# GpSimd's two-step functions cut in two, and their calls put in another order

### What does this kernel compute?

```python
Q = (q @ Wq + bq).reshape(b, s, H, DH).transpose(0, 2, 1, 3)      # K, V from the context
scores = jnp.einsum('bhqd,bhkd->bhqk', Q, K) / jnp.sqrt(jnp.float32(DH))
scores = scores * mask
attn = jax.nn.softmax(scores, axis=-1)
ctx = jnp.einsum('bhqk,bhkd->bhqd', attn, V)
out = ctx.transpose(0, 2, 1, 3).reshape(b, s, H * DH) @ Wo + bo
x = q + out
return (x - mu) * jax.lax.rsqrt(var + LN_EPS) * gamma + beta
```

### What was edited?

Three GpSimd functions that each issued two dependent instructions per tile (`split_input`, `split_probs`, `scale_and_shift`) become six functions of one instruction. The first and second steps, and the negations of maxima, are called in another order. The instructions and their waits are the same. The core of the diff:

```diff
-            def split_input(n, t, tiles):
+            def scale_input(n, t, tiles):
...
+            def split_input(n, t, tiles):
+                for i in tiles:
                     wait_alone(pool, xc_scaled[t], n * DT + i + 1)
...
-            def split_probs(n, p, tiles):
+            def normalize_probs(n, p, tiles):
...
+            def split_probs(n, p, tiles):
+                for i in tiles:
+                    q, a = i // 2, i % 2
...
-            def scale_and_shift(n, tiles):
+            def scale_out(n, tiles):
...
+            def shift_out(n, tiles):
...
                 if prev is not None:
-                    scale_and_shift(prev, range(1, 2))
-                if here is not None:
+                    scale_out(prev, range(1, 2))
+                if here is not None:
+                    normalize_probs(here, 4, range(7, 8))
+                    negate_max(here, 5, range(2, 4))
                     split_probs(here, 4, range(7, 8))
-                    negate_max(here, 5, range(2, 4))
                     scale_sums(here, 5, 1)
...
                 if nxt is not None:
-                    split_input(nxt, "c", range(1, 3))
+                    scale_input(nxt, "c", range(1, 2))
+                    split_input(nxt, "c", range(1, 2))
+                    scale_input(nxt, "c", range(2, 3))
                     scale_biases(nxt)
                 if here is not None:
                     negate_max(here, 7, range(1, 2))
+                if nxt is not None:
+                    split_input(nxt, "c", range(2, 3))
+                if here is not None:
                     scale_sums(here, 7, 0)
...
                 if prev is not None:
-                    scale_and_shift(prev, range(3, 4))
+                    shift_out(prev, range(1, 2))
+                    scale_out(prev, range(3, 4))
                 if nxt is not None:
                     negate_max(nxt, 0, range(0, 2))
                 if here is not None:
+                    normalize_probs(here, 7, range(7, 8))
+                if nxt is not None:
+                    scale_sums(nxt, 0, 0)
+                if here is not None:
+                    add_bo(here, range(0, 1))
                     split_probs(here, 7, range(7, 8))
                 if nxt is not None:
-                    scale_sums(nxt, 0, 0)
-                if here is not None:
-                    add_bo(here, range(0, 1))
-                if nxt is not None:
-                    negate_max(nxt, 0, range(2, 4))
+                    negate_max(nxt, 0, range(2, 3))
+                if prev is not None:
+                    shift_out(prev, range(2, 3))
+                if nxt is not None:
+                    negate_max(nxt, 0, range(3, 4))
                     scale_sums(nxt, 0, 1)
+                if prev is not None:
+                    shift_out(prev, range(3, 4))
+                if nxt is not None:
                     negate_max(nxt, 1, range(0, 3))
-                    split_probs(nxt, 0, range(7, 8))
+                    normalize_probs(nxt, 0, range(7, 8))
                     scale_sums(nxt, 1, 0)
                     negate_max(nxt, 1, range(3, 4))
+                    split_probs(nxt, 0, range(7, 8))
```

More of the change, by code:

```diff
@@ L1226, in scale_sums @@
                                         ALU.mult).then_inc(sum_scaled, 1)
-            def split_probs(n, p, tiles):
+            def normalize_probs(n, p, tiles):
                 for i in tiles:
-                    q, a = i // 2, i % 2
                     wait_alone(pool, p_rounded, tile_no(n, p, i))
@@ L1261, in scale_and_shift @@
                     nc.gpsimd.tensor_tensor(acc[:, q, :], acc[:, q, :], gamma_b[:, :], ALU.mult).then_inc(scaled, 1)
+            def shift_out(n, tiles):
+                for q in tiles:
+                    i = out_no(n, q)
                     pool.wait_ge(scaled, i)
@@ L1269, in body @@
                     scale_sums(here, 2, 0)
+                    normalize_probs(here, 1, range(7, 8))
                     split_probs(here, 1, range(7, 8))
@@ L1276, in body @@
                     negate_max(here, 3, range(2, 3))
+                    normalize_probs(here, 2, range(7, 8))
                     split_probs(here, 2, range(7, 8))
@@ L1288, in body @@
                     scale_sums(here, 4, 0)
+                    normalize_probs(here, 3, range(7, 8))
                     split_probs(here, 3, range(7, 8))
@@ L1293, in body @@
                     deviation(prev)
-                    scale_and_shift(prev, range(0, 1))
+                    scale_out(prev, range(0, 1))
                 if here is not None:
-                    negate_max(here, 5, range(0, 2))
+                    negate_max(here, 5, range(0, 1))
+                if prev is not None:
+                    shift_out(prev, range(0, 1))
+                if here is not None:
+                    negate_max(here, 5, range(1, 2))
                     scale_sums(here, 5, 0)
                 if prev is not None:
-                    scale_and_shift(prev, range(1, 2))
+                    scale_out(prev, range(1, 2))
                 if here is not None:
+                    normalize_probs(here, 4, range(7, 8))
+                    negate_max(here, 5, range(2, 4))
                     split_probs(here, 4, range(7, 8))
-                    negate_max(here, 5, range(2, 4))
                     scale_sums(here, 5, 1)
                 if nxt is not None:
+                    scale_input(nxt, "x", range(0, 1))
                     split_input(nxt, "x", range(0, 1))
@@ L1308, in body @@
                 if nxt is not None:
-                    split_input(nxt, "x", range(1, 2))
+                    scale_input(nxt, "x", range(1, 2))
                 if here is not None:
@@ L1312, in body @@
                 if nxt is not None:
-                    split_input(nxt, "x", range(2, 4))
+                    split_input(nxt, "x", range(1, 2))
+                    scale_input(nxt, "x", range(2, 3))
+                    split_input(nxt, "x", range(2, 3))
+                    scale_input(nxt, "x", range(3, 4))
                 if here is not None:
                     scale_sums(here, 6, 0)
+                if nxt is not None:
+                    split_input(nxt, "x", range(3, 4))
+                if here is not None:
                     negate_max(here, 6, range(2, 3))
+                    normalize_probs(here, 5, range(7, 8))
                     split_probs(here, 5, range(7, 8))
@@ L1319, in body @@
                 if nxt is not None:
+                    scale_input(nxt, "c", range(0, 1))
                     split_input(nxt, "c", range(0, 1))
@@ L1328, in body @@
                     negate_max(here, 7, range(1, 2))
+                if nxt is not None:
+                    split_input(nxt, "c", range(2, 3))
+                if here is not None:
                     scale_sums(here, 7, 0)
                 if nxt is not None:
+                    scale_input(nxt, "c", range(3, 4))
                     split_input(nxt, "c", range(3, 4))
                 if here is not None:
+                    normalize_probs(here, 6, range(7, 8))
+                    negate_max(here, 7, range(2, 3))
                     split_probs(here, 6, range(7, 8))
-                    negate_max(here, 7, range(2, 4))
+                    negate_max(here, 7, range(3, 4))
                 if prev is not None:
-                    scale_and_shift(prev, range(2, 3))
+                    scale_out(prev, range(2, 3))
                 if here is not None:
@@ L1343, in body @@
                 if here is not None:
-                    split_probs(here, 7, range(7, 8))
+                    normalize_probs(here, 7, range(7, 8))
                 if nxt is not None:
@@ L1348, in body @@
                     add_bo(here, range(0, 1))
+                    split_probs(here, 7, range(7, 8))
                 if nxt is not None:
-                    negate_max(nxt, 0, range(2, 4))
+                    negate_max(nxt, 0, range(2, 3))
[3 more added lines that the diff above has]
+                    negate_max(nxt, 0, range(3, 4))
                     scale_sums(nxt, 0, 1)
+                if prev is not None:
+                    shift_out(prev, range(3, 4))
+                if nxt is not None:
                     negate_max(nxt, 1, range(0, 3))
-                    split_probs(nxt, 0, range(7, 8))
+                    normalize_probs(nxt, 0, range(7, 8))
                     scale_sums(nxt, 1, 0)
                     negate_max(nxt, 1, range(3, 4))
+                    split_probs(nxt, 0, range(7, 8))
                     negate_max(nxt, 2, range(0, 1))
```

### What did one profiled run look like?

How to read it: one execution, slowest core, us unless ns; L and a number is a source line. 1 busy time by engine, 2 the same in 40 slices (tenths; PEclk the granted TensorE clock), 3 DMA queues, 4 the chain that set the end, 5 groups by cost and what they waited for, 6 DMA issues and landing times.

```text
span 2346.0 us, 46384 instructions
## 1 busy us (share of the span) xinstructions
PE 2153.8 (92%) x12348; PEld 901.8 (38%) x12348; DVE 1987.7 (85%) x4283; ACT 1789.3 (76%) x3809; POOL 1056.2 (45%) x1576
## 2 busy tenths in 40 slices
PE   2689999999999999999999999999999999999985
PEld 1234434334343433434334443433434334443432
DVE  6689988889888989888888888888889888988882
ACT  3579787787968878786887878778696877878781
POOL 2025363543626345372543627355362634537234
PEclk9799999999999999999999999999999999999997
DMA  5378779696777969788696877969687796868773
GB/s 210 68 140 163 162 152 190 120 182 144 159 157 148 200 117 186 142 162 178 134 193 126 172 155 153 195 116 187 139 166 152 149 201 115 185 135 158 148 143 92
DMA packets 1117594, 363.28 MB, mean 155 GB/s; under 512 B 1073504, under 2 KB 1073504, under 8 KB 1117408
## 3 DMA queue, kind: packets, MB, share of 16 engines
q1 hardware_dynamic: 1114288, 361.58, 75.5%
q10 hardware_dynamic: 3120, 0.01, 0.1%
HBM read 76.30 MB, written 16.78 MB: 40 GB/s over the span
## 4 chain that ended last, share of the span: by engine, by line
PE 62%; DVE 12%; issue 11%; POOL 8%; ACT 4%; DMA 1%; DVEq 1%; POOLq 0%; ACTq 0%; SPq 0%
PE fill_ps L396 14%; PE fill_ps L398 13%; PE fill_ps L397 13%; PE score_ps L449 12%; PE ctx_ps L470 10%; DVE score_ps L923 4%; DVE p L937 3%; ACT probs L621 3%; POOL raw L1199 2%; DVE k L952 1%; POOL acc L1261 1%; POOL acc L1263 1%; DVE row_max L923 1%; POOL bq_scaled L1212 1%; POOL probs L1232 1%
## 5 line engine op out<-in xcount | busy, mean ns | idle before, releaser
L621 ACT ACTIVATE probs<-score_ps,neg_max 128x512 f32<-128x512 f32 x1024 | 693.5, 686 | 263.1 <-POOL neg_max L1219 260.8
L923 DVE CUSTOM_DVE_ANT_0 score_ps<-score_ps,mask_sb,small 128x512 f32<-128x512 f32 x1024 | 723.8, 753 | 97.0 <-PE score_ps L449 91.4
L635 ACT ACTIVATE p<-probs,inv_sum 128x512 f16<-128x512 f32 x1024 | 675.1, 720 | 138.1 <-DVE inv_sum L931 102.7
L937 DVE SCALAR_TENSOR_TENSOR p<-probs,inv_sum,p 128x512 f16<-128x512 f32 x896 | 730.4, 851 | 49.7 <-issue 37.1
L449 PE MATMUL score_ps<-k,q 64*128 64x512 f16 x3072 | 416.8, 388 | 73.9 <-DVE k L952 45.2
L1219 POOL TENSOR_SCALAR neg_max<-row_max 128x2 f32<-128x2 f32 x512 | 125.7, 247 | 692.3 <-DVE row_max L923 684.8
L470 PE MATMUL ctx_ps<-pT,v 128*64 128x512 f16 x3072 | 371.4, 393 | 18.9 <-DMA pT<-p 14.4
L1225 POOL TENSOR_SCALAR down_sum<-row_sum 128x4 f32<-128x4 f32 x256 | 74.6, 292 | 426.1 <-ACT probs L621 417.2
L449 PEld LDWEIGHTS score_ps<-k,q 64*128 64x128 f16 x3072 | 140.0, 95 | 326.7 <-issue 117.4
L470 PEld LDWEIGHTS ctx_ps<-pT,v 128*64 128x64 f16 x3072 | 170.9, 113 | 218.0 <-issue 91.2
L396 PE MATMUL fill_ps<-wv,cT 128*128 128x512 f16 x512 | 198.9, 389 | 31.5 <-DVE k L952 25.7
(11 more groups left out here) (91 smaller groups left out, 3011.1 us busy)
## 6 DMA issues: line engine op xcount, KB each, us to landing
raw<-in_xt SPq DMA_DIRECT2D x64, 256.0 KB, 3.2
raw<-in_ct SPq DMA_DIRECT2D x64, 256.0 KB, 3.2
mask_sb<-in_mask_Bx1xSxS_fk SPq DMA_DIRECT2D x64, 256.0 KB, 3.3
acc<-in_x SPq DMA_DIRECT2D x64, 256.0 KB, 3.1
out<-acc SPq DMA_DIRECT2D x64, 256.0 KB, 2.4
pT<-p SPq DMA_TRANSPOSE x512, 4.5
wq_staged<-in_L_xattn_Wq SPq DMA_DIRECT2D x4, 512.0 KB, 6.9
wk_staged<-in_L_xattn_Wk SPq DMA_DIRECT2D x4, 512.0 KB, 11.1
```

The lines of the kernel that those rows point to most:

```text
L621: nc.scalar.activation(probs[:, i % E_TILES, :], score_ps[:, i % 4, :], ACT.Exp, bias=neg_max[:, p % 2, i:i + 1], accum_out=row_sum[:, p % ...
L635: nc.scalar.activation(p16[:, q, a, 0, :], probs[:, i % E_TILES, :], ACT.Copy, scale=inv_sum[:, p % 2, i:i + 1]).then_inc(p_rounded, 1)
L923: nc.vector.tensor_tensor_reduce(out=score_ps[:, i % 4, :], in0=score_ps[:, i % 4, :], in1=mask_sb[:, q, :], scale=score_scale, scalar=-3. ...
L937: nc.vector.scalar_tensor_tensor(out=p16[:, q, a, 1, :], in0=probs[:, i % E_TILES, :], scalar=inv_sum[:, p % 2, i:i + 1], in1=p16[:, q, a, ...
```

### What were the times without the change?

| | |
|---|---|
| median of 3 runs | 2342.58 us |
| the profiled execution's own time | 2347.79 us |
| its span | 2346.0 us |
| PE busy | 2153.8 us (92%) |
| DVE busy | 1987.7 us (85%) |
| ACT busy | 1789.3 us (76%) |
| POOL busy | 1056.2 us (45%) |
| ACT waiting for a negated maximum from POOL | 260.8 us, 190 times |

### What did the forecast say?

GpSimd's in-order queue was taken to bound the kernel where the change acts. At most 2.6 + 1.6 = 4.2 us a batch, 16 times, 67 us, of which about 47 us should stay: 2296 us, range 2262 to 2334.

### What happened to the run time?

Run time went down by 3.9%.

The changed kernel took 2250.52 us (median of 4 runs, 2249.05 to 2253.91) where the kernel before took 2342.68 us in the runs beside it: a ratio of 0.9612, 95% interval 0.9587 to 0.9636. That is 92 us less, or 3.9%.

The account below looks back on a forecast made before the run.

Parts of the forecast that it names:

- GpSimd's queue bounds, not its busy share: Where the change acts: GpSimd's queue, not its 45% busy share, bounds; twice a batch a negation stands behind long instructions.
- Pair 5 is worth 2.8 us of TensorE's waiting in each of 16 batches: At pair 5 TensorE waits for the K that ScalarE rounds late: 2.8 us each time, 16 times, 45.2 us in all.
- At most 2.6 + 1.6 = 4.2 us a batch: Upper bound: about 2.6 us saved at pair 5 plus 1.6 us at pair 7, 16 times, 67 us.
- A third to a quarter is taken back: Between and after both places: two thirds to three quarters of 67 us stay, about 47 us; later waits may take some back.
- Pair 7 is worth TensorE's 1.22 us: At pair 7, putting the third context tile's subtraction behind the negation saves TensorE's wait of 1.22 us.
- The way to end slower, late transposes of tile 7: Pairs 0 and 7: last tile's subtraction over 1 us later, late transpose stalls TensorE; about 2375 us; slower by over 0.5%: 0.07.

### Why was the prediction wrong?

The kernel came out faster, as forecast, but by 92 us instead of 47, and below the range. Two steps failed: the slower matmuls behind TensorE's wait were put at nothing, and a quarter to a third of the gain was taken off, which the runs did not take back.

The main cause of the gain is one place. At pair 5, the negation of the row maxima, a 0.2 us instruction, stood in GpSimd's queue behind the addition of beta and the subtraction of a probability tile; ScalarE, VectorE and TensorE waited behind it in turn. With the order at pair 5 changed alone (both long instructions behind the negation), the kernel took 2282.16 us against 2341.82 us, 60 of the 92 us. With pair 7's order changed alone (the subtraction of a context tile behind that pair's negation), it took 2323.47 us, another 18 us; with both and nothing else, 2253.47 us, which is all of it within the measurement.

Point by point:

- *GpSimd's queue bounds, not its busy share.* Right. The busy time stayed (1056.2 and 1038.0 us) and the waits went. The Trainium skill ("Perfetto Trace Analysis", section "Per-engine timelines") says of ScalarE, VectorE and GpSimd that they are strict FIFO; the trace agrees, as the negation at pair 5 began at 1283.07 us, 3.95 us after VectorE had its maxima, and right behind the subtraction.
- *Pair 5 is worth 2.8 us of TensorE's waiting in each of 16 batches.* Right in size: 2.74 us were measured. It stands in 14 batches; the first batch has none, and in the last it is 1.9 us. The remaining one of the 16 waits counted, of 4.0 us, is at the start of the run, and stayed there with pair 5's order changed. But the sum took 2.6 us, ScalarE's wait, and nothing for what follows TensorE's wait. Here a term was missed: behind the wait of 2.8 us TensorE ran at half its clock (0.55 of full speed in the next 2.8 us), and that cost 1.40 us more in a mean batch, about 20 us in 14 batches. With beta's addition alone moved behind the negation, TensorE still waited 1.10 us, the clock stayed at 1.00, and the kernel took 2303.6 us, 38 us less, though the waiting alone accounts for 13 x 1.72 = 22 us of that in the 13 middle batches. The drop stood in the profile of before, in the clock of 0.86 in the stretch of 1280.0 to 1289.2 us, and in twelve score matmuls that took 2.76 us.
- *At most 2.6 + 1.6 = 4.2 us a batch.* Wrong as a bound: 6.49 us were measured, 2.74 of the wait, 1.40 of the clock, 1.24 through pair 7, 1.11 later. Adding ScalarE's waits priced the late negation and left out the slower matmuls it causes. The 1.11 us lie around the batch's turn; what makes them was not isolated.
- *A third to a quarter is taken back, as TensorE is nearly always busy between the places and the transposes may wait.* Wrong. With pair 5's order changed alone, TensorE was 4.15 us ahead behind pair 5 and 4.45 us at the end of the batch; nothing was taken back. A full TensorE carries a gain on: it starts its next work earlier, and the work that feeds it came forward too: the next wait, at pair 7, got shorter, not longer.
- *Pair 7 is worth TensorE's 1.22 us.* The size came out, 1.24 us in the whole change and 1.38 us with pair 7's order changed alone, but in part by luck: with both orders changed and nothing else the same stretch gained 1.94 us. In the whole change a GpSimd instruction in front of the negation ran 1.0 us longer (shown below) and took 0.7 us of that.
- *The way to end slower, late transposes of tile 7.* Did not happen: the batch's turn gained (the 1.11 us above) rather than lost, and TensorE's waits for transposed probabilities were two in both kernels, 14.4 us before and 15.6 us after.

Splitting the functions elsewhere, around the inputs of x and the batch's turn, did not pay: a middle batch took 132.98 us in the whole change and 132.89 us with only the orders at pair 5 and pair 7 changed.

### What carries over to other kernels?

In a queue that runs in order, look for tiny instructions whose result another engine waits for, and see which long instructions stand in front that nobody needs yet; splitting a function of two steps matters only because it lets the tiny one in between. Price a wait of TensorE by its length and by the clock of the matmuls behind it: compare their duration with the same group elsewhere. Where one wait is chained through three engines and each shows it, removing it moves all of them. Here the gain was kept to the end of the batch (4.15 us behind pair 5, 4.45 us at its end, with pair 5's order changed alone); a kernel in which a later queue is itself full was not tried.

### What did the runs show of the hardware?

The clock behind a wait: with TensorE idle for 2.80 us at pair 5 the granted clock fell to half (1.2 of 2.4 GHz) in 13 of the 14 batches between 300 and 2150 us; with 1.10 us there, when beta's addition alone was moved, in none. The Trainium skill ("TensorE: Matmul & The Clock Gate", section "What's actually happening") says that a clock gate sets TensorE's clock by how busy it has been recently, and that only two levels were measured in three kernels. The traces agree as to the levels: their clock records have only 0.5 and 1.0.

The same small GpSimd instruction takes from 0.34 to 1.35 us, by what VectorE does. Scaling the K bias (128x8) took 0.35 us in 14 of 16 batches of the kernel before, with VectorE idle, and 1.35 us in 14 of 16 of the kernel after, where it falls under two of VectorE's subtractions of probability tiles. Timeline of the kernel after at pair 7:

```profile
1125.77 0.85 POOL L1215 TENSOR_SCALAR bq_scaled<-bq_col,small 128x8 f32<-128x8 f32 x1
...
1125.80 2.09 DVE L937 SCALAR_TENSOR_TENSOR p<-probs,inv_sum,p 128x512 f16<-128x512 f32 x3
...
1126.60 1.35 POOL L1215 TENSOR_SCALAR bk_scaled<-bk_col,small 128x8 f32<-128x8 f32 x1
...
1127.92 0.19 POOL L1222 TENSOR_SCALAR neg_max<-row_max 128x2 f32<-128x2 f32 x1
...
1128.07 1.15 POOL L1205 TENSOR_TENSOR cT<-raw,cT 128x512 f16<-128x512 f32 x1
...
1128.22 0.69 ACT L621 ACTIVATE probs<-score_ps,neg_max 128x512 f32<-128x512 f32 x1 [1.55 <-POOL neg_max L1222]
...
1128.34 1.09 PE L449 MATMUL score_ps<-k,q 64*128 64x512 f16 x7
```

The negation is ahead of the context tile's subtraction now, but ScalarE still waits 1.55 us for it, 1.0 us of which is the stretched bias. That is why the whole change gains 0.7 us less through pair 7 than the kernel with only the orders at pair 5 and pair 7 changed. There the bias took 0.34 us in 12 of the 13 middle batches, and TensorE's stretch from behind pair 5 to the end of pair 7's scores 20.6 to 20.7 us; in the one batch with 1.35 us the stretch took 21.3 us, as in every middle batch of the whole change (21.3 to 21.5 us). Under one VectorE subtraction instead of two the same instruction took 0.84 us, and under a mask-and-maximum, which reads PSUM, 0.34 us. The Trainium skill ("GPSIMD Engine Reference", section "Key points") says that GpSimd shares its SBUF interfaces with VectorE and contends with VectorE instructions that have two SBUF inputs; the subtraction is one, and the trace agrees.
